# Early expert tiles in halves, a later place for packing, and one-hot rows shared by VectorE and GpSimd

## What was changed

The up-projection, the turning and the down-projection of an early tile become calls for one half each, so that other work can stand between halves. On ScalarE, the scaling of the first early tile moves ahead of the last chunk's attention copies, and bias with ReLU of the first tile ahead of the packing of the last two chunks. On TensorE, the first half of the first up-projection stands ahead of the affinities of the last chunk but one, the last rank and the count ahead of the first down-projection, and the last list behind the second. Of the last two chunks' one-hot rows, VectorE makes three row tiles and GpSimd the fourth, which has a semaphore of its own; the helper scratch that the last chunk's places use is the other of two.

```diff
--- before.py
+++ after.py
@@ -410,7 +410,7 @@
         oh_s = sem("oh_s")
         rank_ready, rank_sb = sem("rank_ready"), sem("rank_sb")
         place_s = sem("place_s")
-        hot_s = sem("hot_s")
+        hot_s, last_hot_s = sem("hot_s"), sem("last_hot_s")
         list_ready, list_s = sem("list_ready"), sem("list_s")
         pk_out = [sem(f"pk_out{f}") for f in range(2)]
         norm_s = [sem(f"norm_s{f}") for f in range(2)]
@@ -549,7 +549,8 @@
 
 
             f = j % 2
-            if 0 in rows:
+            shared = j >= CH - 2
+            if 0 in rows or shared:
                 eng.wait_ge(place_s, j + 1)
                 after(eng, list_ready, j - 1)
             row_number, col_number, position = cst[:, 96:96 + P], cst[:, 96:96 + COLS], cst[:, 96 + COLS:97 + COLS]
@@ -560,6 +561,8 @@
                 ins = eng.tensor_scalar(row_hot[:, f, t, 1], row_number, row, float((j * TC + t) * P - NO_TOKEN),
                                         ALU.is_equal, ALU.mult)
                 if t == TC - 1:
+                    ins.then_inc(last_hot_s if shared else hot_s, 1)
+                elif shared and t == TC - 2:
                     ins.then_inc(hot_s, 1)
 
         block = ctx.enter_context(nc.Block())
@@ -876,6 +879,8 @@
             for t in range(TC):
                 last = pool.tensor_scalar(pks[:, 0, t, 0:D], ys[:, t], small[:, 0, 3, t:t + 1], None, ALU.mult)
             last.then_inc(norm_s[0], 1)
+            one_hots(pool, 1, CH - 2, (3,))
+            one_hots(pool, 0, CH - 1, (3,))
             pool.wait_ge(pk_s, CH)
             pool.memset(gat[:, :, :], 0.0).then_inc(gat_clear, 1)
 
@@ -1107,36 +1112,36 @@
             copy_o(NG - 1, 1)
             copy_rank(CH - 3)
             copy_turned(NG - 1, 1)
+            act.wait_ge(first_table_s, 1)
+            scale_first(0)
             copy_at(CH - 1, 0)
             copy_at(CH - 1, 1)
             store_packed(CH - 3)
-            act.wait_ge(first_table_s, 1)
-            scale_first(0)
             copy_yt(CH - 2, 0)
             copy_yt(CH - 2, 1)
+            copy_first(0, 0)
             copy_afft(CH - 2)
             copy_aff(CH - 2)
-            pack_sum(CH - 2)
+            copy_first(0, 1)
             copy_yt(CH - 1, 0)
             copy_yt(CH - 1, 1)
-            copy_first(0, 0)
             copy_afft(CH - 1)
-            copy_first(0, 1)
             copy_aff(CH - 1)
+            copy_rank(CH - 2)
+            rectify_first(0, 0)
+            rectify_first(0, 1)
             scale_first(1)
-            copy_rank(CH - 2)
+            copy_rank(CH - 1)
+            pack_sum(CH - 2)
             store_packed(CH - 2)
             pack_norm(CH - 1)
-            rectify_first(0, 0)
-            rectify_first(0, 1)
+            copy_first(1, 0)
             pack_sum(CH - 1)
             store_packed(CH - 1)
-            copy_rank(CH - 1)
-            copy_first(1, 0)
             copy_first(1, 1)
-            scale_first(2)
             rectify_first(1, 0)
             rectify_first(1, 1)
+            scale_first(2)
 
             act.wait_ge(table_s, 1)
 
@@ -1456,7 +1461,7 @@
                 pick(CH - 1, i)
             count_experts(dve, 1, link, CH - 1)
             find_places(dve, 1, link, CH - 2)
-            one_hots(dve, 1, CH - 2)
+            one_hots(dve, 1, CH - 2, (0, 1, 2))
             add_list(CH - 3)
 
             dve.wait_ge(count_ready, 1)
@@ -1465,14 +1470,14 @@
             link(dve.tensor_scalar(col(1), col(0), (P - 1) / (2.0 * P), ROUND, ALU.add, ALU.add))
             link(dve.tensor_scalar(col(3), col(1), -ROUND, col(7), ALU.add, ALU.subtract))
             dve.tensor_copy(tiles_colB[:, :], col(3)).then_inc(tiles_s, 1)
-            find_places(dve, 1, link, CH - 1)
+            find_places(dve, 0, link, CH - 1)
             dve.wait_ge(ends_ready, 1)
             link(dve.tensor_copy(col(5), ps[0:E, RING_BANK["ends", CH, 0], 0:1]))
             link(dve.tensor_scalar(col(6), col(5), col(3), cst[0:E, 99 + COLS:100 + COLS], ALU.add, ALU.add))
             link(dve.tensor_scalar(col(9), col(5), col(8), None, ALU.subtract))
             number_columns(LATE, col(5), col(6)).then_inc(past_s, 1)
             add_list(CH - 2)
-            one_hots(dve, 1, CH - 1)
+            one_hots(dve, 0, CH - 1, (0, 1, 2))
             dve.wait_ge(numbers_ready, 1)
             choose_columns(RING_BANK["table", CH, 0], LATE, FIRST).then_inc(table_s, 1)
             add_list(CH - 1)
@@ -1739,6 +1744,8 @@
 
                 f = j % 2
                 pe.wait_ge(hot_s, j + 1)
+                if j >= CH - 2:
+                    pe.wait_ge(last_hot_s, j - (CH - 3))
                 ring_free("list", j, 0)
                 for b in range(2):
                     dst = ps[:, RING_BANK["list", j, 0], b * P:(b + 1) * P]
@@ -1925,11 +1932,6 @@
             values(NG - 1, 0, NS - 1)
             project(CH - 2, 1)
             rank(CH - 3)
-            turn_output(NG - 1, 1)
-            turn_attention(CH - 1, 0)
-            turn_attention(CH - 1, 1)
-            project(CH - 1, 0)
-            project(CH - 1, 1)
             pe.wait_ge(first_table_s, 1)
 
             def expert_at(i):
@@ -1945,35 +1947,34 @@
                     mm = transpose(ps[:, 3, c * P:(c + 1) * P], gat_first[k][:, c * P:(c + 1) * P])
                 mm.then_inc(et_first_ready, 1)
 
-            def up_first(k):
+            def up_first(k, half):
                 e = expert_at(k)
-                wait_apart(pe, w_ready, e + 1)
-                pe.wait_ge(et_first_sb, k + 1)
-                for half in range(2):
-                    for c in range(DC):
-                        mm = pe.matmul(ps[:, half, :], eT_first[:, k % 2, c],
-                                       w_cols[:, bass.ds(e * EACH + (c * F + half * HALF), HALF)],
-                                       start=(c == 0), stop=(c == DC - 1))
-                    mm.then_inc(h_first_ready, 1)
-
-            def turn_inner_first(k):
-                for half in range(2):
-                    pe.wait_ge(h_first_sb[half], k + 1)
-                    for b in range(4):
-                        at = half * HALF + b * P
-                        mm = transpose(ps[:, 2 - 2 * half, b * P:(b + 1) * P], h_first[:, at:at + P])
-                    mm.then_inc(ht_first_ready, 1)
-
-            def down_first(k):
+                if half == 0:
+                    wait_apart(pe, w_ready, e + 1)
+                    pe.wait_ge(et_first_sb, k + 1)
+                for c in range(DC):
+                    mm = pe.matmul(ps[:, half, :], eT_first[:, k % 2, c],
+                                   w_cols[:, bass.ds(e * EACH + (c * F + half * HALF), HALF)],
+                                   start=(c == 0), stop=(c == DC - 1))
+                mm.then_inc(h_first_ready, 1)
+
+            def turn_inner_first(k, half):
+                pe.wait_ge(h_first_sb[half], k + 1)
+                for b in range(4):
+                    at = half * HALF + b * P
+                    mm = transpose(ps[:, 2 - 2 * half, b * P:(b + 1) * P], h_first[:, at:at + P])
+                mm.then_inc(ht_first_ready, 1)
+
+            def down_first(k, half):
                 e = expert_at(k)
                 bank, at = y_first[k]
-                for half in range(2):
-                    pe.wait_ge(ht_first_sb[half], k + 1)
-                    for b in range(4 * half, 4 * half + 4):
-                        mm = pe.matmul(ps[:, bank, at:at + D], h_first[:, b * P:(b + 1) * P],
-                                       w_cols[:, bass.ds(e * EACH + (DC * F + b * D), D)],
-                                       start=(b == 0), stop=(b == FC - 1))
-                mm.then_inc(y_first_ready, 1)
+                pe.wait_ge(ht_first_sb[half], k + 1)
+                for b in range(4 * half, 4 * half + 4):
+                    mm = pe.matmul(ps[:, bank, at:at + D], h_first[:, b * P:(b + 1) * P],
+                                   w_cols[:, bass.ds(e * EACH + (DC * F + b * D), D)],
+                                   start=(b == 0), stop=(b == FC - 1))
+                if half == 1:
+                    mm.then_inc(y_first_ready, 1)
 
             def turn_tokens(k, u, rounds, bank=0):
                 pe.wait_ge(gat_in[u], 16 * rounds)
@@ -1983,35 +1984,49 @@
                 mm.then_inc(et_ready, 1)
 
             turn_first(0)
+            turn_output(NG - 1, 1)
+            turn_attention(CH - 1, 0)
+            turn_attention(CH - 1, 1)
+            project(CH - 1, 0)
+            project(CH - 1, 1)
             turn_y(CH - 2, 0)
             turn_y(CH - 2, 1)
+            up_first(0, 0)
             affinity(CH - 2)
+            up_first(0, 1)
             turn_affinity(CH - 2)
-            up_first(0)
             turn_y(CH - 1, 0)
             turn_y(CH - 1, 1)
+            turn_inner_first(0, 0)
             affinity(CH - 1)
+            turn_inner_first(0, 1)
             turn_first(1)
             turn_affinity(CH - 1)
             rank(CH - 2)
```

(22 more changed lines are left out.)

## The computation

```python
x = x + attention(layernorm(x), q_w, k_w, v_w, o_w)      # x: (4, 1024, 256) float32, 16 heads, causal, ALiBi
# second half, on y = layernorm(x), rows flattened to (4096, 256)
aff = y @ centroids.T                                     # (4096, 8)
eid = argmax(aff, -1)                                     # one expert for each token
alpha = sigmoid(sum(y * centroids[eid], -1))
yln = layernorm(y) * ln_g[eid] + ln_b[eid]
h = relu(yln @ w1[e] + b1[e])                             # e = eid, hidden width 1024
x = x + y + alpha * (h @ w2[e] + b2[e])
```

## The kernel as it stood

| what | before |
|---|---|
| median of three runs | 973.36 us |
| the profiled execution's own time, and its span | 968.91 us, 967.2 us |
| TensorE (PE) busy over the span | 909.4 us, 94% |
| VectorE (DVE), ScalarE (ACT), GpSimd (POOL) busy | 636.4, 532.5, 442.2 us |
| 640 to 680 us: PE busy, granted clock | 29.05 us, 0.92 |
| 680 to 690 us: PE busy, granted clock | 9.44 us, 0.65 |
| 700 to 770 us: granted clock | 1.00 |

### One profiled run, no edit

The page is one execution under the profiler, slowest core; times in us unless marked ns, Lnnn a source line. Parts: engine busy times, 40 slices in busy tenths (PEclk is TensorE's granted clock), DMA queues, the critical chain, the costliest instruction groups (busy, mean ns, idle before and its releaser), DMA issues.

```text
span 967.2 us, 19090 instructions
## 1 busy us (share of the span) xinstructions
PE 909.4 (94%) x6067; PEld 546.3 (56%) x6068; DVE 636.4 (66%) x2071; ACT 532.5 (55%) x913; POOL 442.2 (46%) x749
## 2 busy tenths in 40 slices
PE   5999999999999999999999999977999999999996
PEld 3655533333443443433443433445799999999995
DVE  3558788888888888788888888356344344344342
ACT  2644577667766667567567566744443443443440
POOL 3544423332258576667685776753222322322321
PEclk9999999999999999999999999999799999999998
DMA  6796655433651654456428505797111111111100
GB/s 205 191 235 159 161 68 68 57 39 42 90 68 39 96 68 62 84 57 89 83 31 133 64 10 132 274 325 239 46 47 50 43 54 45 52 53 34 48 21 1
DMA packets 68014, 88.57 MB, mean 92 GB/s; under 512 B 9899, under 2 KB 52254, under 8 KB 67746
## 3 DMA queue, kind: packets, MB, share of 16 engines
q1 hardware_dynamic: 60836, 71.36, 38.2%
q0 software_dynamic: 4992, 12.61, 4.4%
q10 hardware_dynamic: 2112, 3.68, 1.3%
HBM read 63.88 MB, written 26.10 MB: 93 GB/s over the span
## 4 chain that ended last, share of the span: by engine, by line
PE 77%; DVE 13%; POOL 3%; issue 2%; DMA 2%; SPq 1%; ACT 1%; ACTq 0%; POOLq 0%; DVEq 0%
PE ps L2022 13%; PE ps L2032 13%; PE ps L1665 13%; PE ps L1625 13%; PE ps L1646 10%; DVE ps L1212 6%; PE ps L1558 4%; PE ps L1900 4%; PE ps L1696 2%; DVE mx L1215 2%; PE ps L1887 2%; DMA arena<-in_L_attn_x_dram 2%; PE ps L1973 1%; PE ps L1954 1%; SPq L648 1%
## 5 line engine op out<-in xcount | busy, mean ns | idle before, releaser
L994 ACT ACTIVATE arena<-ps 128x1024 f32<-128x1024 f32 (+3 forms) x384 | 295.8, 813 | 113.1 <-PE ps L1646 111.4
L1212 DVE CUSTOM_DVE_ANT_0 ps<-ps,mask_home 128x512 f32<-128x512 f32 (+3 forms) x512 | 240.9, 514 | 37.7 <-PE ps L1625 33.9
L1625 PE MATMUL ps<-arena 99*128 99x512 bf16 (+3 forms) x768 | 229.1, 330 | 20.6 <-DVE mx L1212 12.6
L1625 PEld LDWEIGHTS ps<-arena 99*128 99x128 bf16 x768 | 73.0, 96 | 209.9 <-DVE mx L1212 89.2
L1646 PE MATMUL ps<-arena 102*128 102x512 bf16 (+3 forms) x768 | 188.1, 326 | 0.1
L1215 DVE TENSOR_REDUCE mx<-ps 128x1 f32<-128x512 f32 x256 | 165.6, 686 | 31.5 <-PE ps L1625 29.6
L1665 PE MATMUL ps<-arena 128*32 128x512 f32 (+3 forms) x1536 | 163.6, 498 | 0.0
L804 POOL TENSOR_SCALAR_AFFINE_SELECT arena<-arena 128x512 f32<-128x512 f32 x128 | 81.7, 638 | 151.5 <-ACT arena L994 150.5
L2022 PEld LDWEIGHTS ps<-arena 128*128 128x128 f32 x1152 | 134.3, 192 | 1.9
L2022 PE MATMUL ps<-arena 128*128 128x128 f32 x1152 | 134.4, 275 | 0.0
L2032 PE MATMUL ps<-arena 128*128 x576 | 130.3, 379 | 0.0
(11 more groups left out here) (205 smaller groups left out, 933.6 us busy)
## 6 DMA issues: line engine op xcount, KB each, us to landing
arena<-qk_parts SPq DMA_DIRECT2D x192, 128.0 KB
arena<-in_L_ffn_w_dram SPq DMA_DIRECT2D x16, 1024.0 KB, 13.2
qk_parts<-arena SPq DMA_DIRECT2D x32, 384.0 KB, 2.9
arena<-in_L_attn_x_dram SPq DMA_DIRECT2D x15, 512.0 KB, 5.2
packed_tokens<-arena SPq DMA_DIRECT2D x5, 1026.0 KB, 9.2
packed_tokens<-arena ACTq DMA_DIRECT2D x3, 1026.0 KB, 7.8
arena<-mrows SPq DMA_DIRECT2D x96, 4.0 KB, 1.8
b2r<-in_L_ffn_b_dram SPq DMA_DIRECT2D x1, 1024.0 KB
```

The source lines that it names most:

```text
L994: act.activation(probs[s % 3][:, 2 * p:2 * p + 2, c:], ps[:, 2 * p:2 * p + 2, c:], ACT.Exp).then_inc(exp_s, 1)
L1212: dve.tensor_tensor_reduce(src, src, maskF[:, HALF - w:], 1.0, LOW, ALU.add, ALU.max, dst).then_inc(max_s, 1)
L1625: pe.matmul(ps[:, score_bank(n, s, h), 0:chunk_cols(s)], q_aug[u][0:KS, t // 4, h, (t % 4) * P:(t % 4 + 1) * P], k_aug[u][0:KS, h, c * HAL ...
```

## Timing with the edit

Faster: a run takes 0.8% less time than it did.

The changed kernel took 963.08 us (median of 6 executions, 960.25 to 965.63). The kernel before took 969.89 us (median of 6, the first three executions among them, 969.25 to 973.92); the ratio is 0.992, with a 95% interval of 0.9899 to 0.9941. The three executions that the prediction started from had a median of 973.36 us, 3.5 us above that of the six.

A forecast was written before the change was run, and what follows sets the result against it. The late loop is bound by TensorE and untouched, so only its earlier start counts: gains of 2.54 + 1.42 + 2.69 = 6.65 us, less 2.0 charged, net 4.65; 973.36 less 4.65 gives 968.7 us, between 964 and 974.

The forecast's parts named there:

- the term for the clock: Second early down-projection: if half tiles fill TensorE's idle time before it, 6.40 us falls to 3.71, bringing back 2.69 us.
- the shared one-hot rows: Last two chunks' one-hots: Pool takes one row tile of each from DVE, at 0.71 us apiece, gaining 1.42 us.
- the wait ahead of the first down-projection: TensorE waits 2.54 us for ScalarE, which packs before rectifying; rectifying first should remove most, counted as 2.54 us.
- what was charged against it: Affinities of the last chunk but one move behind the first half up-projection, out of the weight wait's shadow: 2.0 us lost.
- The feared slower way: TensorE idles until the weights are reported, its clock stays low, DVE waits shift, late store holds weight copies: 976 us.

The follow-up runs named there:

- fitting filler: The kernel before with eleven unused 128x128 by 128x128 matmuls in TensorE's idle gaps before the tile numbers and the last list; 969.16 us, ratio 0.9981.

## Review

### Why the prediction was right in direction and too small

**Main cause.** The change made the kernel faster, 963.08 against 969.89 us at a ratio of 0.992 (0.9899 to 0.9941), chiefly because TensorE's idle gaps between the first early down-projection and the late loop are filled, so that its granted clock stays at 1.00 there, where it averaged 0.84 before. In the two profiles that stretch fell from 31.92 to 25.91 us: 3.94 us are less busy time for nearly the same work, 2.06 us are shorter waits. That filling the gaps is enough to keep the clock up is shown by a kernel with the old order in which useless matmuls fill two of them: its second down-projection took 3.72 us in place of 6.40, and the stretch 28.35 us. Over all executions the mean granted clock was 0.9933 in the changed kernel and 0.9874 to 0.9880 before; by an estimate from clock and span the lower clock cost at most 5.2 to 5.8 us less, of some 8 us. The share of the clock over all executions is that estimate, and not measured by itself.

**What failed: the sizes in the sum, and the base.** The forecast of 968.7 us was 5.6 us too high. Of these, 3.5 us are the time before from which the gain was subtracted (973.36 us, where six executions have a median of 969.89), and 2.2 us are the gain, 4.65 us in the forecast and 6.8 measured. Inside the gain the term for the clock was 2.69 us and measured 3.94; shorter waits behind the first down-projection had no term of their own and measured 2.06; the shared one-hot rows were charged at 1.42 us and brought nothing; the wait ahead of the first down-projection, less what was charged against it, was to bring 0.54 us and brought 0.02. The errors partly cancel, so that the sum came as near as it did is in part luck.

**Right: the clock, as a mechanism.** The prediction said that the second down-projection would go from 6.40 to 3.71 us if halves of tiles filled the idle time. It went to 3.72. The term was sized too small: the lower clock had also slowed the last list (1.06 us in place of 1.89) and the choice of tokens (0.61 in place of 1.04), and all of it together was 3.94 us and not 2.69. Nor was this one fall all that the old order invites: in a second profile of the kernel before, the first down-projection, behind a 2.54 us gap, took 5.40 us too. One trace of such a kernel shows one draw.

**Wrong: the shared one-hot rows, charged at 1.42 us.** The changed kernel with VectorE making all four row tiles again took 962.16 us, ratio 0.9917, the same. GpSimd took 2.88 us for a row tile that costs VectorE 0.71 alone, and slowed VectorE meanwhile: three tiles took it 2.79 us, four alone 2.93. On the last chunk VectorE saved nothing either (3.22 us for three), and it would not have mattered, since its one-hots were done 2.5 us before the last list was started. The term was also larger than the wait that it was to shorten, 1.32 us, and counted a row tile for each of two chunks, though only the last chunk's list waited for one-hots.

**Wrong in its parts: the wait of 2.54 us ahead of the first down-projection, and the 2.0 us charged against it.** The stretch from the first up-projection to the first down-projection took 12.81 us after and 12.83 before. Packing no longer held up the rectifying, but the last rank and the count now stand ahead of the down-projection, and the affinities behind half of the up-projection feed them; the two cancelled almost exactly, where the prediction left 0.5 us. TensorE did more in that stretch, 10.59 us of busy time against 9.54, and idled less, 2.22 us against 3.29.

**Missing: the waits behind.** The prediction named the 1.32 us wait for one-hots but not what it would become, and gave the 1.62 us wait for tile numbers no price. Both are gone from the changed kernel, as half tiles stand in the one place and the second down-projection ahead of the list in the other; PE's idle time in the stretch fell by 2.06 us. Moving the last list behind the second down-projection while keeping tiles whole gained nothing (ratio 1.0018, the stretch 31.71 us), because TensorE then waited 1.51 us for ScalarE. The changed kernel with only the list left in its old place gained less than the full change (ratio 0.9946, the stretch 28.24 us), because a wait of 1.42 us for the one-hots was followed by the lower clock, and the second down-projection took 5.40 us. It takes the move and the rest of the change; whether the halves on TensorE or ScalarE's new order do more in that rest no run tells.

**The base.** The prediction subtracted 4.65 us from 973.36, the median of three executions. Over 25 later executions of the same kernel the median was 971.46, and over six that include the first three 969.89. The forecast ended at 968.7 us, with a range of 964 to 974; the measured 963.08 lies 0.9 us under the range. Three executions were too few for a base: in five of eight profiles, of kernels with either order of work, the granted clock dipped in attention, which no kernel here changes, and TensorE came out of it at 643.4 to 644.0 us where it otherwise did at 638.0 to 639.8. With the net taken as a share, the forecast was 0.48% faster and the measured gain is 0.8%.

**The feared slower way** did not come. TensorE did idle until SyncE had reported the weights (2.22 us) and the clock did fall to 0.50 in the first up-projection, whose halves took 2.94 and 2.16 us; but in the kernel before it fell there as well (5.39 us for the whole). ScalarE's copies of first weights waited 2.79 us for the later store, but TensorE's idle time behind the first down-projection fell all the same.

**Open.** The fitting filler of two gaps won 3.6 us in its stretch and only 1.8 us over twelve executions (0.9981, 0.9968 to 0.9994). In its trace 2.2 us of the 3.6 were lost ahead of the stretch, where nothing was changed: the weights were reported 1.42 us later, and the first up-projection took 6.21 us against 5.39. Whether that repeats is not known. A third gap, 2.54 us ahead of the first down-projection, was left open in it, and behind that gap the clock fell in one of two profiles of the kernel before; no run filled that gap alone. In the two profiles compared, the weights were also reported 1.26 us sooner in the changed kernel, counted from the rank of the last chunk but two (11.09 us against 12.35). This delay was 11.09 to 12.30 us in the three profiles with the new order and 12.32 to 13.77 in the five with the old, so some of the gain may lie there; no run tells whether the order of work does it, and it is not credited to the change.

### What to carry to other kernels

In a passage of short dependent steps, price an idle gap of TensorE by what the clock does behind it and not by its length: here two gaps of 1.62 and 1.32 us came with 3.9 us of slower matmuls. Pieces of independent work placed in the gaps, with the order on ScalarE that feeds them, brought 6.0 us here, and shortening the chain that made one of the gaps brought nothing that could be measured. Before moving work to a second engine to shorten a chain, check that the chain still ends last once the order has changed, and that the second engine doesn't slow the first: here VectorE's three row tiles took 2.79 us beside GpSimd's one, where four had taken 2.93.

### What the runs showed of the hardware that was not expected

The granted clock fell behind a stretch in which no single gap exceeded 1.63 us, with matmuls between them, in both profiles of the kernel before and in the one with the last list moved. How long it stays low in one execution is not settled by the order of work alone: over 25 executions of the kernel before the mean granted clock lay between 0.982 and 0.991, and the dips in attention, to 0.50 from 125 to 130 us, were there in one profile of it and not in the other.

VectorE was slowed beside GpSimd in two degrees. Beside GpSimd's one-hot operations, VectorE's of 0.33 to 0.35 us stretched to at most 0.50. Beside GpSimd's clearing of the gather buffers, one VectorE operation of 0.33 us took 1.48 and ended as the clearing did (678.50 against 678.42 us), in the changed kernel:

```profile
676.58 1.84 POOL L885 MEMSET arena<- 128x1539 f32 x1
```

```profile
676.76 0.33 DVE L559 TENSOR_SCALAR col_hot<-cst,place 128x256 bf16<-128x256 f32 x1
677.02 1.48 DVE L560 TENSOR_SCALAR row_hot<-cst,place 128x128 bf16<-128x128 f32 x1
```

The Trainium skill, "SBUF — State Buffer", section "SBUF: two separate sides", says that VectorE's two-port modes and GpSimd share one pair of ports as an exclusive lock, and that the loser blocks for the whole instruction. The 1.48 us agree with it, though the operation ahead of it, which began 0.18 us into the clearing, took its usual 0.33; the one-hot operations, at most 0.17 us longer beside GpSimd's of 0.78 to 1.16, show less than that. With all one-hots on VectorE the clearing took 1.38 us, and one VectorE operation beside it 1.36.
